# Two chained cross-attentions: a new order of the events of an item, moments gathered through DRAM, and stack loads issued by GpSimd

**Profiler page.** The page is one execution under the profiler, slowest core; times in us unless marked ns, Lnnn a source line. Parts: engine busy times, 40 slices in busy tenths (PEclk is TensorE's granted clock), DMA queues, the critical chain, the costliest instruction groups (busy, mean ns, idle before and its releaser), DMA issues.

```text
span 1604.4 us, 19382 instructions
## 1 busy us (share of the span) xinstructions
PE 1391.4 (87%) x5600; PEld 538.7 (34%) x5600; DVE 949.2 (59%) x1094; ACT 889.2 (55%) x1233; POOL 179.1 (11%) x124
## 2 busy tenths in 40 slices
PE   4679879999999889988998899898899989989865
PEld 1223233433333333423434233342333333333322
DVE  4665666575766556566566557655575765664231
ACT  1035647565656656555574556656465665757632
POOL 3000010101020010101101020110102010010110
PEclk7679989999999999999999899999999999999976
DMA  4764827365554617355372545636364563611110
GB/s 136 147 112 117 149 72 143 74 151 105 117 127 110 120 63 156 86 134 103 97 137 69 129 91 119 126 99 114 74 149 93 119 136 80 112 52 48 40 50 13
DMA packets 108371, 167.22 MB, mean 104 GB/s; under 512 B 24160, under 2 KB 29808, under 8 KB 108160
## 3 DMA queue, kind: packets, MB, share of 16 engines
q1 hardware_dynamic: 79360, 114.15, 36.4%
q10 hardware_dynamic: 28928, 51.91, 10.5%
HBM read 105.13 MB, written 44.07 MB: 93 GB/s over the span
## 4 chain that ended last, share of the span: by engine, by line
PE 44%; SPq 12%; DVE 11%; DMA 9%; issue 9%; ACT 6%; ACTq 2%; DVEq 0%
PE att L530 15%; PE ring L439 9%; PE spare L432 6%; PE ring L501 6%; SPq L346 5%; DVE row_max L871 4%; PE ring L517 4%; SPq L313 3%; DMA probs<-inv_dram 3%; DMA inv_dram<-dens 3%; DVE x L915 2%; PE spare L487 2%; ACT probs L571 2%; DMA den_dram<-raw 2%; SPq L348 2%
## 5 line engine op out<-in xcount | busy, mean ns | idle before, releaser
L871 DVE TENSOR_REDUCE row_max<-ring 128x2 f32<-128x1024 f32 x512 | 607.2, 1218 | 237.7 <-PE ring L517 225.1
L571 ACT ACTIVATE probs<-ring 128x1024 f32<-128x1024 f32 x512 | 507.6, 1022 | 225.3 <-PE ring L501 219.5
L530 PE MATMUL att<-probs,values 128*33 128x512 f32 x2048 | 522.5, 616 | 7.7 <-ACT raw L659 4.7
L501 PE MATMUL ring<-q_stack,k_stack 51*128 51x512 f32 x1024 | 231.2, 451 | 44.3 <-DVE row_max L871 32.8
L517 PE MATMUL ring<-k_stack,q_stack 49*128 49x512 f32 x1024 | 233.2, 454 | 37.6 <-issue 19.7
L530 PEld LDWEIGHTS att<-probs,values 128*33 128x33 f32 x2048 | 91.2, 111 | 238.0 <-issue 221.2
L501 PEld LDWEIGHTS ring<-q_stack,k_stack 51*128 51x128 f32 x1024 | 97.6, 189 | 168.1 <-DVE row_max L871 75.5
L517 PEld LDWEIGHTS ring<-k_stack,q_stack 49*128 49x128 f32 x1024 | 100.2, 193 | 147.9 <-issue 99.5
L487 PE MATMUL spare<-probs2T,values 128*128 128x512 f32 x256 | 122.9, 625 | 5.0 <-DVE k L861 2.6
L439 PE MATMUL ring<-w1v_sb,ctx_v 128*128 128x256 f32 x256 | 84.8, 503 | 44.7 <-DVE row_max L871 44.7
L782 POOL TENSOR_TENSOR xs<-xs,mask_b 128x512 f32<-128x512 f32 x32 | 40.0, 1271 | 624.5 <-ACT mask_b L704 624.5
(11 more groups left out here) (67 smaller groups left out, 965.6 us busy)
## 6 DMA issues: line engine op xcount, KB each, us to landing
q_stack<-parts_q SPq DMA_DIRECT2D x192, 128.0 KB, 4.4
k_stack<-parts_k SPq DMA_DIRECT2D x192, 128.0 KB, 7.1
xs<-x_dram ACTq DMA_DIRECT2D x32, 512.0 KB, 3.7
parts_q<-split SPq DMA_DIRECT2D x32, 512.0 KB, 5.3
parts_k<-split SPq DMA_DIRECT2D x32, 512.0 KB, 5.1
ctx_v<-ctx_dram ACTq DMA_DIRECT2D x32, 512.0 KB, 3.7
ctx_k<-ctx_dram ACTq DMA_DIRECT2D x16, 512.0 KB, 4.9
mean<-raw SPq DMA_DIRECT2D x256, 32.0 KB
```

Of the source, the lines that this page charges most:

```text
L501: last = nc.tensor.matmul(ps[:, a, :], k_stack[p][rows, h, kb * P:kb * P + P], q_stack[p][rows, h, :], start=True, stop=True)
L530: last = nc.tensor.matmul(att[STRIP * a:STRIP * a + COLS, :], values[p][:, kb, HALF * a + h, :], probs[h % 2][:, kb, a, :], start=(kb == 0 ...
L571: nc.scalar.activation(probs[h % 2][:, kb, :, :], slot("st", b, t), ACT.Exp, scale=SCALE).then_inc(exp_done.sem, 1)
L871: nc.vector.reduce_max(row_max[:, t // 16, :, t % 16], slot("mx", d, t), axis=AX.X).then_inc(max_done.sem, 2)
```

**Starting point.**

| | before |
|---|---|
| median of 3 runs | 1605.26 us (1593.11 to 1614.63) |
| profiled execution, its own time | 1606.24 us |
| its span | 1604.4 us |
| TensorE busy, share of the span | 1391.4 us, 87% |
| VectorE busy | 949.2 us, 59% |
| ScalarE busy | 889.2 us, 55% |
| GpSimd busy | 179.1 us, 11% |
| chain that ended last: TensorE, SyncE's queue, VectorE, DMA, issue | 44%, 12%, 11%, 9%, 9% |

**Reference program.**

```python
# x, ctx: (16, 256, 512) fp32; both layers run on every batch item; the mask is all ones
def layer0(x, mask, kv):                      # 16 heads of width 16
    q = Wq @ x + bq;  k = Wk @ kv + bk;  v = Wv @ kv + bv
    attn = softmax((q * scale) . k, over keys)          # per head, 512 x 512
    mean = attn @ v;  ex2 = attn @ (v * v)
    std = sqrt(relu(ex2 - mean * mean))
    xn = masked_instance_norm(x, mask)                  # over the 512 positions of a channel
    return (xn * std + mean) * mask
def layer1(x1, x2):                           # one head of width 32
    q = W1q @ x1 + b1q;  k = W1k @ x2 + b1k;  v = W1v @ x2 + b1v
    return softmax(q . k, over keys) applied to v, + x1
out = layer1(layer0(x, mask, ctx), ctx)
```

**Modification.** Nearly every event of `AT` gets another block. Of an item's k and q, k now comes first, and the first half of the stacks is loaded at block -32 instead of -28, the second half at -18 instead of -20. The 24 loads of the stacks per item are issued by GpSimd instead of SyncE; the function is the same in its waits and transfers. SyncE stores the moments of a pair with 2 transfers to DRAM instead of placing them with 6, and one later event, `gather`, brings the denominators in with one transfer and mean and second moment with four. The multiplications of the mean by the inverses and the subtraction of the squared mean go from GpSimd to VectorE. `inv_den` and `square` get buffers of their own instead of lying in `probs2`; the waits for the reuse of `probs2` go, and `mean` and `ex2` have one buffer instead of two.

```diff
 AT = {
-    ("q", 0): -49, ("q", 1): -47, ("k", 0): -33, ("k", 1): -30, ("shift", 0): -7, ("shift", 1): 1, ("k2", 0): 28,
-    ("q2", 0): 38, ("s2", 0): 40, ("s2", 1): 42, ("s2", 2): 43, ("s2", 3): 44, ("t2", 0): 46, ("t2", 1): 47,
-    ("t2", 2): 48, ("t2", 3): 49, ("o2", 0): 51, ("o2", 1): 52,
+    ("k", 0): -55, ("k", 1): -52, ("q", 0): -48, ("q", 1): -46, ("shift", 0): -10, ("shift", 1): 1, ("k2", 0): 24,
+    ("q2", 0): 37, ("s2", 0): 39, ("s2", 1): 41, ("s2", 2): 43, ("s2", 3): 44, ("t2", 0): 47, ("t2", 1): 48,
+    ("t2", 2): 49, ("t2", 3): 50, ("o2", 0): 51, ("o2", 1): 52,
     ("v", 0): -9, ("v2", 0): 32,
-    "load q": -52, "load k": -37, "load maskrow 0": -32, "load maskrow 1": -21, "load v": -11, "load x": 22,
-    "load ctx 1": 15, "mask": 24, "x sums 0": 28, "x sums 1": 29, "mean^2": 31, "sqrt": 33, "scale 0": 45,
+    "load q": -52, "load k": -59, "load maskrow 0": -32, "load maskrow 1": -21, "load v": -11, "load x": 22,
+    "load ctx 1": 15, "mask": 24, "x sums 0": 26, "x sums 1": 27, "mean^2": 30, "sqrt": 32, "scale 0": 46,
     "result": 53,
-    "v^2": -8, "mask x 0": 25, "mask x 1": 25, "mean 0": 30, "mean 1": 30, "var 0": 32, "var 1": 32,
-
-    "invert": 24, "ex2": 30, "stats": 30, "clamp": 33, "x scale": 34, "x shift": 35, "x mask": 35, "scale 1": 45,
-
-    "store q": -46, "store k": -29, "stack 0": -28, "stack 1": -20, "shift 0": -6, "shift 1": 2, "pack den": 22,
-    "spread inv": 28,
+    "v^2": -8, "mask x 0": 25, "mask x 1": 25,
+
+    "invert": 25, "stats": 28, "moments": 29, "var": 31, "x scale": 34, "x shift": 35, "scale 1": 46,
+
+    "store k": -51, "store q": -45, "stack 0": -32, "stack 1": -18, "shift 0": -9, "shift 1": 2, "gather": 23,
+    "spread inv": 26,
 }
 BIG = {AT[_kind, 0] % BLOCKS: (_kind, -(AT[_kind, 0] // BLOCKS), 0) for _kind in ("v", "v2")}
 FILLERS = {_when % BLOCKS: (*_job[:1], -(_when // BLOCKS), _job[1]) for _job, _when in AT.items()
...
                    for p in range(2)] for h in range(2)]
-    den_dram = [nc.dram_tensor(f"den_dram{p}", (HEADS, T), fp32, kind="Internal").ap() for p in range(2)]
+    moments_dram = [nc.dram_tensor(f"moments_dram{p}", (HEADS, COLS, T), fp32, kind="Internal").ap() for p in range(2)]
...
         dens = sb("dens", [P, HEADS * T // P], fp32)
-        means = [sb(f"mean{p}", [P, CH, T], fp32) for p in range(2)]
-        ex2s = [sb(f"ex2{p}", [P, CH, T], fp32) for p in range(2)]
+        mean, ex2 = sb("mean", [P, CH, T], fp32), sb("ex2", [P, CH, T], fp32)
+        inv_den, square = sb("inv_den", [P, CH, T], fp32), sb("square", [P, CH, T], fp32)
...
-        inv_den, square = probs2[:, 0:CH, :], probs2[:, CH:2 * CH, :]
...
         shift_in = [Tally(f"shift_in{h}", 32) for h in range(2)]
-        moments_in = [Tally(f"moments_in{n}", 16 * 6 * HALF // 2) for n in range(2)]
-        den_in = Tally("den_in", 16)
+        moments_out = [Tally(f"moments_out{n}", 16 * HALF) for n in range(2)]
...
@@ -333,29 +315,32 @@
                     sp.dma_start(parts_dram[n][p][:, half * P:half * P + P, :].rearrange("s p t -> p s t"),
                                  split[:, half, :, :].bitcast(fp32)).then_inc(parts_out[n].sem, 16)
-            def compact(d, p, j):
+            def store_moments(d, p, j):
                 sp.wait_ge(*att_copied.after(d, j + 1))
                 if j == 0:
                     sp.sem_inc(turns, 1)
-                    sp.wait_ge(*x_shifted.after(d - 1, 0))
+                    sp.wait_ge(*moments_in.after(d - 1, 0))
                     sp.sem_inc(turns, 1)
                     sp.wait_ge(*den_in.after(d - 1, 0))
                 for a in range(2):
-                    for m, dst in enumerate((means[p], ex2s[p])):
-                        sp.dma_start(dst[D * j:D * j + D, a, :], raw[j % 2][STRIP * a + D * m:STRIP * a + D * m + D, :])\
-                            .then_inc(moments_in[j % 2].sem, 16)
-                    sp.dma_start(den_dram[p][HALF * a + j:HALF * a + j + 1, :],
-                                 raw[j % 2][STRIP * a + 2 * D:STRIP * a + COLS, :]).then_inc(moments_in[j % 2].sem, 16)
-
-            def pack_denominators(d, p):
-
-                for n in range(2):
-                    sp.wait_ge(*moments_in[n].after(d + 1, 0))
-                    sp.sem_inc(turns, 1)
+                    sp.dma_start(moments_dram[p][HALF * a + j], raw[j % 2][STRIP * a:STRIP * a + COLS, :])\
+                        .then_inc(moments_out[j % 2].sem, 16)
+
+            def gather(d, p):
+
+                sp.wait_ge(*moments_out[0].after(d + 1, 0))
+                sp.sem_inc(turns, 1)
+                sp.wait_ge(*moments_out[1].after(d + 1, 0))
+                sp.sem_inc(turns, 1)
                 sp.wait_ge(*inv_out.after(d, 0))
-                sp.dma_start(dens[:, :], den_dram[p].rearrange("h (c t) -> (h c) t", t=HEADS * T // P))\
+                sp.dma_start(dens[:, :], moments_dram[p][:, 2 * D, :].rearrange("h (c t) -> h c t", t=HEADS * T // P))\
                     .then_inc(den_in.sem, 16)
+                sp.wait_ge(*x_shifted.after(d, 0))
+                for m, dst in enumerate((mean, ex2)):
+                    for a in range(2):
+                        sp.dma_start(dst[:, a, :], moments_dram[p][HALF * a:HALF * a + HALF, D * m:D * m + D, :])\
+                            .then_inc(moments_in.sem, 16)
             def spread_inverses(d):
...
@@ -366,7 +351,9 @@
                     .then_inc(inv_out.sem, 16)
                 sp.wait_ge(*inv_out.after(d, 16))
                 sp.sem_inc(turns, 1)
-                sp.wait_ge(*made["t2"].after(d, 0))
+                sp.wait_ge(*mean_made.after(d, 0))
+                sp.sem_inc(turns, 1)
+                sp.wait_ge(*ex2_made.after(d, 0))
                 for half in range(CH):
                     sp.dma_start(inv_den[:, half, :],
                                  inv_dram[half * HALF:half * HALF + HALF, :].unsqueeze(1).to_broadcast([HALF, D, T]))\
...
+                act.wait_ge(*moments_out[j % 2].after(d, 32 * (j // 2)))
                 nc.scalar.activation(raw[j % 2][:, :], att[:, :], ACT.Copy).then_inc(att_copied.sem, 1)
...
+            def load_stack(d, p, half):
+                pool.wait_ge(*made["st"].after(d - 2, 16 * half + 16))
+                pool.sem_inc(pool_turns, 1)
+                pool.wait_ge(*stack_in[half].after(d, 0))
+                pool.sem_inc(pool_turns, 1)
+                pool.wait_ge(*parts_out[0].after(d, 32))
+                pool.sem_inc(pool_turns, 1)
+                pool.wait_ge(*parts_out[1].after(d, 32))
+                pool.sem_inc(pool_turns, 1)
+                here = slice(half * HALF // 2, half * HALF // 2 + HALF // 2)
+                for n, (stack, order) in enumerate(((q_stack[p], Q_PARTS), (k_stack[p], K_PARTS))):
+                    for a in range(2):
+                        for j, part in enumerate(order):
+                            row, ch = STRIP * a + D * j, P * a + P // 2 * half
+                            src = parts_dram[n][p][part, ch:ch + P // 2, :]
+                            pool.dma_start(stack[row:row + D, here, :].bitcast(fp32),
+                                         src.rearrange("(h d) t -> d h t", d=D)).then_inc(stack_in[half].sem, 16)
+
             def body(b, p):
                 for t in range(BLOCKS):
...
+                    for half in range(2):
+                        when = AT[f"stack {half}"]
+                        d = due(b, t, when)
                         if d is not None:
-                            pool.wait_ge(*moments_in[0].after(d + 1, 0))
-                            pool.wait_ge(*moments_in[1].after(d + 1, 0))
...
@@ -881,20 +867,26 @@
                     if d is not None:
                         dve.wait_ge(*den_in.after(d, 16))
                         nc.vector.reciprocal(dens[:, :], dens[:, :]).then_inc(inv_made.sem, 1)
-                    d = due(b, t, AT["ex2"])
-                    if d is not None:
-                        dve.wait_ge(*moments_in[0].after(d + 1, 0))
-                        dve.wait_ge(*moments_in[1].after(d + 1, 0))
+                    d = due(b, t, AT["stats"])
+                    if d is not None:
+                        instance_stats(d)
+                    d = due(b, t, AT["moments"])
+                    if d is not None:
+                        dve.wait_ge(*moments_in.after(d + 1, 0))
                         dve.wait_ge(*inv_in.after(d, 16 * CH))
+                        for half in range(CH):
+                            nc.vector.tensor_tensor(out=mean[:, half, :], in0=mean[:, half, :], in1=inv_den[:, half, :],
+                                                    op=ALU.mult).then_inc(mean_made.sem, 1)
                         for half in range(CH):
                             nc.vector.tensor_tensor(out=ex2[:, half, :], in0=ex2[:, half, :], in1=inv_den[:, half, :],
                                                     op=ALU.mult).then_inc(ex2_made.sem, 1)
-                    d = due(b, t, AT["stats"])
```

(61 more changed lines are left out.)

**Estimate beforehand.** TensorE was taken to bound the kernel. Per item, gains of 2 us (inverses), 2.1 ("issue" waits) and 1.8 (clock) less 1.5 (VectorE) net 4.4 us, 70 us over 16 items: 1535 us, 1480 to 1610 in 8 of 10 cases.

**Outcome.** New time over old: 1.027, so slower.

| | before | after |
|---|---|---|
| median | 1606.9 us (4 runs) | 1648.1 us (4 runs) |
| ratio, with its 95% interval | | 1.027 (1.018 to 1.036) |
| profiled execution, its own time | 1606.2 us | 1642.9 us |
| its span | 1604.4 us | 1641.1 us |

A forecast was written before the change was run, and what follows sets the result against it.

The forecast's parts named there:

- the inverses were to be there in time: VectorE's multiplication by the spread inverses: with stack loads off SyncE's queue and fewer moment stores, it gains 2 us an item.
- The waits at the head of an iteration: TensorE's "issue" waits, 22.9 us in all, read as late first stack halves; loading four blocks earlier gains 2.1 us an item.
- One item taken as 90.6 us: Time from one multiplication by the inverses to the next; 11 or 12 us of it were open to the change.
- VectorE takes over two products and a subtraction: Work moved from GpSimd: about 3.5 us more an item on VectorE, mostly hidden, charged as 1.5 us.
- The clock: TensorE's mean clock of 0.96 cost up to 3.6 us an item; fewer gaps should bring back about half, 1.8 us.
- The rival that I named: GpSimd issues loads above about 2 us each, second half lands late, 5 us lost an item: 1685 us; slower had 0.13.

**Why the prediction was wrong.**

**The main cause of the slower time.** Moving the loads of the partition-stacked q and k (the stack loads, in two halves of twelve) from SyncE to GpSimd costs 5.3 points of the time, and it costs nearly all of them through the order of transfers. With the loads given back to SyncE and all else as in the change, the kernel took 1564.3 us instead of 1648.1 (ratio to before 0.974 against 1.027). In the new layout SyncE's list puts the twelve loads of the second half, 1.5 MB, behind the store of the inverses of the denominators and their spread over the partitions. GpSimd's list has neither, so the loads left as soon as the x mask was made, at 752 to 758 us in the trace, and the 32 KB inverse store issued at 758.4 shared the DMA engines with them (busy share 1.03 from 756 to 762 us): it landed in 8.7 us (median) instead of 1.5. VectorE then stood 5.8 us an item before its products by the inverses, the second layer's job behind them kept a PSUM bank (the spare bank) from TensorE, and TensorE waited 3.2 us on average and up to 7.7 us for it once an item. With these products and what hangs on them one block later the kernel took 1589.8 us, although the store still landed in 8.7 us: the late store costs through VectorE's wait. With GpSimd still issuing every load, but the second half made to wait until the inverses were spread, the kernel took 1569.8 us: so 78 of the 84 us are the order and not the issuing engine. The two profiled executions differ by 76 us in their spans: 9.6 came before the first item's "x shift" on VectorE (241.0 us against 231.4 with SyncE's loads), 62 in the twelve items after it (93.8 us each against 88.7), and the rest in the last three.

One more small store lands late in the kernel after: that of the row maxima (`shift<-neg_max`, 32 KB), which stands ahead of the inverse store in SyncE's list and took 7.7 us in the chain. It is no part of the 84 us. SyncE stood 101.1 us per 1000 us for these stores, and 146.5 in the faster kernel with its own loads; in the kernel before it was 51.4, and what the difference costs in the new layout is not shown.

The Trainium skill states this in "DMA: Bandwidth & Descriptors", section "Issuing engines are not separate DMA queues": transfers issued by different engines end up on the same 16 DMA engines and interleave, and issuing from several engines saves only sequencer time. The trace agrees: for the twelve loads 12 x 0.45 us of SyncE's issuing were saved, and 7 us were lost on the inverse store.

**Step by step.**

- With the stack loads off SyncE's queue the inverses were to be there in time, for a gain of 2 us an item. This is the step that failed, in its sign: VectorE waited longer for them, not less. I read the loads at 735.9 us ahead of the inverse store at 744.5 in the trace before, and took their going off the queue for their going out of the way. The new layout with SyncE's loads has them behind the store already, since both events fall on one block and the store and spread come first in the code; the wait is 4.0 us per 1000 us there. GpSimd's list, which holds no event of the inverses, sends them ahead. In the change as made the wait went from 17.5 to 64.0 us per 1000 us, 4 us an item the wrong way. In the old order the step holds as far as the wait goes: with the loads moved to GpSimd and nothing else changed it is no longer among VectorE's waits, yet the kernel took 1654.9 us, 3.1% slower than before, while other transfers came late (VectorE's wait for the denominators rose from 19.4 to 61.3 us per 1000 us). So freeing the queue of the loads was never a gain by itself.
- The waits at the head of an iteration, 22.9 us per 1000 us, were read as the first half of the stacks landing late, to go with loads four blocks earlier. They went, but the reading was wrong, and that it came true is luck. The items of the kernel before fall in two kinds, eight of about 90.0 us and four of 97.6 to 99.5 among the first twelve; with the new layout and SyncE's loads eleven of twelve take 88.0 to 88.7 us and one 90.1. Each of the long items holds two of these waits, 5.7 us together (22.9 / 4). One pair, in TensorE's timeline of the kernel before:

```profile
715.06 0.49 PE L501 MATMUL ring<-q_stack,k_stack 51*128 51x512 f32 x2 [2.17 <-issue]
718.57 0.80 PE L517 MATMUL ring<-k_stack,q_stack 49*128 49x512 f32 x2 [3.02 <-issue]
```

  The last of the twelve loads of the first half had been issued at 703.4 us and landed in at most 8.5 us, so by 711.9; the first of the two waits began at 712.9. In the other three long items too the loads had all landed, about a microsecond before the first wait began. What came in just ahead of the end of each wait was code. The DMA queues of the stretch from 705 to 722 us have four packets of instructions of 16 KB each, begun at 708.1, 712.5, 715.5 and 720.2 us (in the row: packets, MB, share of 16 engines).

```profile
q8 instruction: 4, 0.07, 1.9%
```

  The same four packets stand at each of the four pairs of waits, and these come once in two items, at the start of each round of the kernel's loop, whose body is two items. From 600 to 1200 us this queue brought 28 packets in the kernel before and in the run that moves the loads in the old order, and none in the kernel after and in any run with the new layout, though all have the same loop. The rows of the whole executions, before and after:

```profile
q8 instruction: 59, 0.97, 0.3%
q8 instruction: 23, 0.38, 0.1%
```

  So the waits at the head of an iteration are TensorE standing for its next instructions, as far as the times of waits and packets show it, and the new layout ended them because the loop's code was no longer brought in again in every round. Why it no longer was, no run shows: none changed this alone.
- One item taken as 90.6 us. That was one of the short ones; the mean was 92.9. The loss that goes with these waits was mis-sized with it: a long item cost 8.7 us more than a short one, where I counted 22.9 / 11 = 2.1 us an item of pure waiting and a share of the clock. Over the four long items that is 35 us.
- VectorE takes over two products and a subtraction, 3.5 us more an item, of which 1.5 us were charged. That term was mis-sized, from a piece of 1.77 us that I read as two products; it is one. By the groups of instructions before and after (busy us, mean ns of one; before over 300 to 1300 us, after over the whole kernel) a product took 1.23 us on average while GpSimd worked on the mean beside it (0.68 to 1.78 us), and 0.69 us now:

```profile
L890 DVE TENSOR_TENSOR ex<-ex,probs 128x512 f32<-128x512 f32 x20 | 23.7, 1229 | 23.1 <-DMA probs<-inv_dram 17.5 <-DMA mean<-raw 5.6
```

```profile
L878 DVE TENSOR_TENSOR mean<-mean,inv_den 128x512 f32<-128x512 f32 x32 | 20.7, 689 | 90.2 <-DMA inv_den<-inv_dram 90.2
```

  Four products cost 2.8 us where two cost 2.5, the subtraction took 1.2 us, and a small step of the statistics right behind the products (128x2) fell from 0.92 to 0.23 us. VectorE's busy time rose by 9 us in the whole kernel, 0.6 us an item.
- The clock. The mean granted clock of the steady stretch was 0.96 before, 0.97 after, and 1.00 with SyncE's loads, where TensorE's gaps are short: the gain that I had expected from it comes once the long gaps are gone. It has a share in the loss as well. By TensorE's busy time in 1000 us (903.7 and 932.9), an item of 93.8 us in the kernel after holds 84.8 us busy and 9.0 idle, and one of 88.7 us with SyncE's loads 82.7 busy and 6.0 idle. So of the 5.1 us between them about 3 are idle time and about 2 the same matmuls taking longer; this split is an estimate from those two rows.
- The rival that I named, GpSimd issuing a load in over 2 us, was the wrong one: it took 0.51 us against SyncE's 0.45.

Without the move to GpSimd the change is a gain, though a smaller one than forecast: 1564.3 us, 2.6% (about 40 us) faster than before, where I summed 70 us. The two profiled executions differ by 39 us, and the four long items alone are worth 35. So most of this gain goes with the waits for code, which the prediction did not have; no run takes them away alone. The forecast missed because one part of the change, which I had counted as a gain, cost 84 us.

**What to carry to other kernels.**

A load moved to another engine's queue loses its place in the old one's order. Before moving it, list which small transfers on the critical path the old engine would issue ahead of it, in the order of the kernel as it will be; if there is one, give the moved load a wait on it (78 us here, for one wait), or leave it where it was. A slot in a software schedule is a place in one engine's list: on an engine with little to do it sets no time at all, and only a semaphore holds a transfer back.

A wait that a profile gives to nothing ("issue"), at the start of each round of a loop, can be the loop's own code coming in. Look at the DMA queues for packets of instructions in that stretch before blaming a data transfer.

**What the runs showed of the hardware.**

- The code of a loop can come in by DMA again in every round. In the kernel before, TensorE's waits for nothing that the profile names (2.2 to 3.9 us each) stood beside packets of instructions, four of 16 KB within 17 us; in the kernel after, with the same 5600 matmuls and the same loop, no such packet came between 600 and 1200 us, and the waits were gone.
- A 32 KB store of 128 partitions issued right behind 1.5 MB of loads on another queue took 8.7 us to land (median), and 1.5 us without them. In the kernel before, where it stood in SyncE's own list some 7 us behind the loads, it took 4.2 us.
- GpSimd issued plain 128 KB loads at 0.51 us each (median), beside a VectorE that was busy for 63% of the time; SyncE took 0.43 to 0.45 us. The q and k loads landed in 4.6 and 7.9 us (medians) against 5.1 and 7.8 with SyncE in the new layout, and in 4.8 and 8.3 us against 4.3 and 7.1 in the old one, where GpSimd sent them at other times.
- A product of two 128x512 fp32 tiles on VectorE took 0.69 us, and 1.23 us on average (up to 1.78) where GpSimd multiplied tiles of the same size at that time; GpSimd's took 1.70 us there, and 1.27 us for another product of that size with no such product on VectorE beside it.
